# A recurrent block with routed experts on eight cores: stage borders without GpSimd's drain, splits and scatters placed anew, and the down product two groups behind

## The chip, the cores and the metric

The kernel runs on the 8 cores of one Trainium2 chip. Each core has five engines that run their own instruction streams and meet at semaphores: PE (TensorE, matrix products), DVE (VectorE), ACT (ScalarE), POOL (GpSimd) and SP (SyncE, here only a queue for transfers). The metric is the device time of one execution in microseconds, of the slowest core; less is better. The cores share no data: each works on one sequence of the batch.

## The reference, cut to what matters

The input is 8 sequences of 1024 tokens with 128 channels. Per token it is normalised, goes through two state-space branches (one forward, one over the reversed sequence) and through a mixture of 160 experts of which each token takes 8; the two results are multiplied and added to the input.

```python
xn = _layernorm(x, axis=-1)
s = _L0_attn_ref(xn, ...)             # (out_f + out_b[:, ::-1]) * 0.5
g = _silu(_L0_ffn_ref(xn, ...))
x = x + s * g

# _mamba2, one direction: projection, 4-tap convolution with SiLU, recurrence, gate, RMS norm, projection
h = h * dA[..., None, None] + (dt_t[..., None] * x_t)[..., None] * B_t[:, None, None, :]
y_t = jnp.einsum('bhpn,bn->bhp', h, C_t)
y = y * _silu(z)
y = y * rsqrt(mean(y * y) + 1e-05) * norm_w

# _L0_ffn_ref: sigmoid router, 8 of 160 experts, weights normalised and scaled
h1 = silu(einsum('th,eih->eti', x, w_gate))
routed = einsum('eti,ehi->th', h1 * combine.T[:, :, None], w_down)
shared = silu(x @ w_gate_shared.T) @ w_down_shared.T
```

## The kernel before

A core works through six stages, each a `Block` of its own: every engine has its program in it, and at its end all five meet in a barrier before the next stage's programs start. In the plain form of `Block` POOL also drains its own transfer queue (the software queue of the profile) at that border.

1. `route` (L128 on) normalises the tokens, computes the router's logits and the top 8, and from counts a slot for each of the 8192 (token, expert) pairs, so that pairs of the same two experts lie in rounds of 128 slots; four rounds are a group of 512 slots. SP fills the slot table in DRAM with zeros in 18 transfers. POOL then begins to scatter.
2. `prepare` (L456 on) computes decays and small tables, loads the gate weights in four chunks into `gate_stage`, sums their magnitudes on ACT (L620) for a power-of-two scale, and computes the shared expert.
3. `run_ssm` for the first of four super-steps (L740 on), with all eight convolutions of it as a prologue. SP loads the down weights.
4. `run_experts` (L1092 on): for each group SP loads 512 slots, PE turns them (L1219), ACT copies them (L1274), PE makes the up product with three fp16 products per round (L1241 to L1243), ACT applies SiLU (L1282), DVE masks the rows of the other expert (L1317), PE makes the down product in fp32 (L1250), ACT copies it (L1289) and POOL stores it (L1198). Beside it run convolutions for the second super-step (four pairs, one every five groups: L700, L712, L725, L733) and 64 small DVE operations that pick the weights (L1306, three per group). `LAG` says how many groups the down product is behind the up product; `NHIDDEN` is the number of buffers between SiLU and down product. On core 0 there are 29 groups; groups beyond the sure 16 stand in `If`s on a register, `total`.
5. `run_ssm` for the other three super-steps, with POOL fetching the experts' rows of tiles 0 to 5 (L102, 48 fetches) and adding those of tiles 0 to 3 (L117).
6. `write_out` (L1342 on): tiles 4 to 7 are added up by DVE (L1406), the RMS factor is a power on POOL (L1378), and `finish` (L1409) multiplies, adds the input, and SP stores. POOL fetches tiles 6 and 7 (L1373); a fetch of tile 7 waits for the addition of the same row of tile 6.

**The scatters.** There are 64, each an indirect transfer on POOL (L95) of one row of 512 bytes per partition, each followed by a `pause`, a small memset with a wait (L85 to L89). `m.scatter_cuts` (L1492) says which are issued in which stage: 0 and 1 in `route`, 2 to 16 in `prepare`, 17 to 63 in the first `run_ssm`. The experts' stage waits for all of them (L1186).

**The splits.** The gate weights are needed as two fp16 parts. For each of 8 pieces ACT writes the high part (`split_high`, L446) and then DVE the low part (`split_low`, L452). `EARLY_PIECES` = 4 of them are done at the end of `prepare` (L605, L632), the other four in the convolution prologue of the first `run_ssm` (L1514, with j from -4 to -1).

The order on each engine is the order in which the program text issues it; no scheduler moves anything. In the experts' stage the steps are written as `step(g)` per engine:

```python
def step(g):            # PE
    turn(g + 1)
    up(g)
    if g >= LAG:
        down(g - LAG)
```

## Time and profile before

| what | us |
|---|---|
| median of three runs | 381.59 (380.92 to 385.08) |
| profiled execution | 383.01 |
| span of core 0 in it, the slowest | 381.2 |
| spans of the other cores | 371.1 to 379.9 |
| route, until POOL's second scatter is over | 0 to 42.7 |
| prepare | 44.0 to 80.2 |
| first state-space stage: arithmetic / scatters end | 124 / 159.4 |
| experts: SP's first load to ACT's last copy | 163.7 to 251.0 |
| second state-space stage | 258.1 to 335.7 |
| output | 339.9 to 381.2 |

A row of a timeline gives the start in us from the span's start, the time that it lasted (of all of its instructions where there are several), engine and line, what is written and read, the count, and in brackets the idle time of the engine before it with what ended it. An arrow to another engine's queue (PEq, POOLq) at a stage's start means the barrier. Busy shares over the whole span say little here, since each stage has another limit: POOL is busy for 54% of the span, DVE for 60%, PE for 52%. TensorE's granted clock is given as a share of 2.4 GHz.

### The profile page before, as it was taken

Reading aid. Unit: us, or ns where it says so; the run is one execution under the profiler, and the core shown is the slowest. Engines: PE = TensorE matmul, PEld = TensorE weight load, DVE = VectorE, ACT = ScalarE, POOL = GpSimd, SP = SyncE. Lnnn points to the kernel's source line nnn. Section 1 sums busy time; section 2 is a strip of 40 time slices with the busy share of each in tenths; the row PEclk is TensorE's granted clock in tenths of the full one; section 3 lists DMA queues with packets and bytes.
Section 4 is the critical chain, followed back from the end, with each engine's and each line's share of the span. In section 5 each row is a group of like instructions: output and inputs, shape, how many; then the busy total and the mean of one; then the engine's idle time right before and its main releaser. Section 6 shows DMA issues by size and latency. Waiting matters only on the chain. (4 is left out here: it accounts for less than half of the span.)

```text
span 381.2 us, 5600 instructions; the slowest of 8 cores (371.1 to 381.2 us)
## 1 busy us (share of the span) xinstructions
PE 198.6 (52%) x1537; PEld 165.4 (43%) x1537; DVE 227.2 (60%) x736; ACT 177.3 (47%) x401; POOL 207.0 (54%) x303
## 2 busy tenths in 40 slices
PE   0763301435697000049988989929879878810000
PEld 0551000422486000048877878927767667700000
DVE  3687544579865000018797895416999997602752
ACT  1500125866544000027788788924677777412000
POOL 4500688148888888601322323317878889848064
PEclk9966555555689555559999999986999999965555
DMA  6999298039511111154566556621111111121111
GB/s 183 331 320 337 69 289 319 21 84 341 209 41 43 41 41 41 34 165 140 171 192 193 168 172 219 220 89 31 47 43 38 39 44 42 42 66 45 49 41 35
DMA packets 35574, 48.03 MB, mean 126 GB/s; under 512 B 5236, under 2 KB 25588, under 8 KB 34516
## 3 DMA queue, kind: packets, MB, share of 16 engines
q1 hardware_dynamic: 26980, 30.25, 26.0%
q0 software_dynamic: 6416, 16.00, 13.3%
q10 hardware_dynamic: 2144, 1.37, 1.5%
q8 instruction: 15, 0.25, 0.3%
q14 instruction: 19, 0.16, 0.2%
HBM read 25.77 MB, written 21.84 MB: 125 GB/s over the span
## 5 line engine op out<-in xcount | busy, mean ns | idle before, releaser
L95 POOL DMA_INDIRECT token_slots<-x_parts,slot x64 | 67.3, 1051 | 56.3 <-issue 24.2
L102 POOL DMA_INDIRECT gate_stage<-token_slots,slot x64 | 61.9, 966 | 35.5 <-DVE moe L1406 12.3
L1198 POOL DMA_DIRECT2D token_slots<-gate_stage x29 | 21.9, 756 | 70.7 <-ACT gate_stage L1289 70.7
L1274 ACT ACTIVATE gate_stage<-ex_xt_ps 128x1024 f16<-128x1024 f16 x31 | 31.7, 1026 | 47.9 <-PE ex_xt_ps L1219 47.9
L1306 DVE SCALAR_TENSOR_TENSOR gate_stage<-code,picked 128x160 f32<-128x160 f32 x64 | 21.2, 380 | 42.9 <-PEq L748 42.9
L1317 DVE SCALAR_TENSOR_TENSOR gate_stage<-place,bound,gate_stage 128x128 f32<-128x128 f32 x116 | 33.0, 347 | 21.2 <-ACT gate_stage L1282 20.9
L1219 PE MATMUL ex_xt_ps<-ident,gate_stage 128*128 128x128 f16 x248 | 19.9, 227 | 43.2 <-DMA gate_stage<-token_slots 43.2
L1219 PEld LDWEIGHTS ex_xt_ps<-ident,gate_stage 128*128 128x128 f16 x248 | 17.3, 102 | 44.6 <-issue 43.6
L1250 PE MATMUL ex_y_ps<-wd,gate_stage 128*128 x232 | 33.1, 286 | 6.2 <-DVE gate_stage L1317 5.9
L1250 PEld LDWEIGHTS ex_y_ps<-wd,gate_stage 128*128 128x128 f32 x232 | 28.1, 191 | 9.3 <-issue 9.1
L88 POOL MEMSET rest<- 128x256 f32 x88 | 28.7, 327 | 0.1
L700 PE MATMUL s_u_ps<-xt,w_in 128*128 128x259 f32 x48 | 18.4, 520 | 15.5 <-DVE s_conv_sums L725 7.0
L1029 DVE TENSOR_TENSOR_SCAN s_reach<-s_decay_ps,ident 128x512 f32<-128x512 f32 x16 | 19.5, 1216 | 10.3 <-PE s_decay_ps L842 10.3
L1241 PE MATMUL ex_up_ps<-gate_stage,wg 128*128 128x128 f16 x120 | 24.1, 225 | 1.1 <-ACT gate_stage L1274 1.1
L1243 PE MATMUL ex_up_ps<-gate_stage,wg 128*128 128x128 f16 x120 | 24.2, 225 | 0.0
L1242 PE MATMUL ex_up_ps<-gate_stage,wg 128*128 128x128 f16 x120 | 23.8, 222 | 0.0
L1289 ACT ACTIVATE gate_stage<-ex_y_ps 128x512 f32<-128x512 f32 x29 | 17.4, 601 | 9.0 <-PE ex_y_ps L1250 8.9
L1282 ACT ACTIVATE gate_stage<-ex_up_ps,gate_back 128x512 f32<-128x512 f32 x30 | 20.9, 697 | 0.7 <-PE ex_up_ps L1243 0.7
L725 DVE SCALAR_TENSOR_TENSOR picked<-s_u_ps,conv_w,picked 128x256 f32<-128x256 f32 x48 | 19.5, 474 | 0.0
L700 PEld LDWEIGHTS s_u_ps<-xt,w_in 128*128 128x128 f32 x48 | 10.5, 245 | 20.6 <-DVE s_conv_sums L725 9.2
L1406 DVE SCALAR_TENSOR_TENSOR moe<-gate_stage,pick_w,moe 128x128 f32<-128x128 f32 x32 | 11.2, 350 | 9.5 <-DMA gate_stage<-token_slots,slot 7.2
L620 ACT ACTIVATE out<-gate_stage 128x2560 bf16<-128x2560 f32 x4 | 9.3, 2336 | 14.1 <-DMA gate_stage<-in_w_gate_dram 14.1
(237 smaller groups left out, 560.0 us busy)
## 6 DMA issues: line engine op xcount, KB each, us to landing
token_slots<-zero SPq DMA_DIRECT2D x18, 512.0 KB, 13.2
gate_stage<-token_slots SPq DMA_DIRECT2D x33, 256.0 KB, 3.1
token_slots<-gate_stage POOLq DMA_DIRECT2D x29, 256.0 KB, 3.2
gate_stage<-in_w_gate_dram SPq DMA_DIRECT2D x4, 1280.0 KB, 17.0
wd<-in_w_down_dram SPq DMA_DIRECT2D x4, 1280.0 KB, 15.0
token_slots<-x_parts,slot POOLq DMA_INDIRECT x64, 2.2
gate_stage<-token_slots,slot POOLq DMA_INDIRECT x64, 2.6
wg<-in_x_dram SPq DMA_DIRECT2D x2, 256.0 KB, 5.1
```

Source lines behind the costliest of these rows:

```text
L88: nc.gpsimd.memset(m.rest[:], 0.0).then_inc(m.rested, 1)
L95: nc.gpsimd.indirect_dma_start(out=m.dram.slots, out_offset=bass.IndirectOffsetOnAxis(ap=m.slot[:, k:k + 1], axis=0), in_=m.x_parts[:, k / ...
L102: nc.gpsimd.indirect_dma_start(out=m.fetched[:, k, :], out_offset=None, in_=m.dram.slot_out, in_offset=bass.IndirectOffsetOnAxis(ap=m.slot ...
L700: nc.tensor.matmul(self.u_ps[T % 2][:], m.w_in[:, d, cols], m.xt[:, at:at + SS + NCONV - 1], start=True, stop=True).then_inc(self.S["u_rea ...
L1198: pool.dma_start(rows(m.dram.slot_out, k), y[k % NY][:]).then_inc(stored[k % NY], 16)
L1219: last = nc.tensor.transpose(xt_ps[g % 2][:, s, P * c:P * (c + 1)], x_in[g % NX][:, c, DM * s:DM * (s + 1)], m.ident16[:])
L1241: nc.tensor.matmul(out, weights(m.wg_hi, at), xh, start=True, stop=False)
L1242: nc.tensor.matmul(out, weights(m.wg_hi, at), xl, start=False, stop=False)
L1243: last = nc.tensor.matmul(out, weights(m.wg_lo, at), xh, start=False, stop=True)
L1250: last = nc.tensor.matmul(y_ps[g % 2][:, P * c:P * (c + 1)], hidden[g % NHIDDEN][:, c, :], weights(m.wd, at), start=True, stop=True)
L1274: nc.scalar.activation(x_t[g % 2][:].rearrange("p s t -> p (s t)"), xt_ps[g % 2][:].rearrange("p s t -> p (s t)"), ACT.Copy).then_inc(S["x ...
L1317: last = nc.vector.scalar_tensor_tensor(hidden[g % NHIDDEN][:, c, :], m.place[:], m.bound[:, n:n + 1], raw[g % NHIDDEN][:, c, :], ALU.is_l ...
```

## The change

Six edits, in one diff:

- All six `Block`s (five places in the text, since `run_ssm` is used twice) are opened with `no_gpsimd_drain=True`: a border is then semaphores alone, and POOL doesn't drain its queue there.
- `EARLY_PIECES` is gone. Of the 8 pieces none is split in `prepare`; pieces 0 to 3 take the places in the convolution prologue, pieces 4 to 7 go beside the four units of the first super-step (`split` is called with j from -4 to 3).
- `scatter_cuts` goes from (2, 17) to (2, 22): 20 scatters in `prepare` and 42 in the first `run_ssm`, instead of 15 and 47.
- ACT's four sums in `prepare` all stand behind the decay's exponential; two stood ahead of it.
- `LAG` goes from 1 to 2 and `NHIDDEN` from 2 to 3. Each engine's loop in the experts' stage then runs one step more.
- In `write_out` DVE adds up tiles 4 and 5 first, ahead of its wait for the RMS factor, and then finishes six tiles; and POOL computes the factor after its first fetch, not after its fifth.

```diff
--- before.py
+++ after.py
@@ -58,13 +58,12 @@
 REST = 256
 
 
-LAG, NX = 1, 4
+LAG, NX = 2, 4
 
 NCH = 4
 CH = NE * INTER // NCH
 PIECES = 2 * NCH
 
-EARLY_PIECES = 4
 ZERO = GROUP * DM
 
 ZGROUPS = 2
@@ -172,7 +171,7 @@
                  "parts_hi parts_lo logits_ready logits_done dt_ready dt_copied dt_stored probs_done mask_done counts_ready "
                  "rank_ready step consts pool_step table_ready pair_done bound_in bound_ready slots_done")
         S = {n: sem(n) for n in names.split()}
-        block = ctx.enter_context(nc.Block())
+        block = ctx.enter_context(nc.Block(no_gpsimd_drain=True))
 
         def half(t, h):
             return t[:, TPB * h:TPB * (h + 1), :]
@@ -495,7 +494,7 @@
-        block = ctx.enter_context(nc.Block())
+        block = ctx.enter_context(nc.Block(no_gpsimd_drain=True))
@@ -602,8 +601,6 @@
             bound_powers(0, 1)
             V.tensor_scalar(m.gate_back[:], pow2[:], 1.0 / (XSCALE * SUM_TOP), None, ALU.mult)
             V.tensor_scalar(up[:], up[:], SUM_TOP, None, ALU.mult).then_inc(S["scaled"], 1)
-            for i in range(EARLY_PIECES):
-                split_low(nc, m, i, dve)
 
         @block.scalar
         def _(act):
@@ -620,18 +617,13 @@
                     nc.scalar.activation(magnitudes, chunk(m.gate_stage, c), ACT.Abs,
                                          accum_out=part_sum[:, c:c + 1]).then_inc(S["summed"], 1)
 
-            sums(0, NCH // 2)
             act.wait_ge(S["dt_done"], 1)
             act.wait_ge(S["a_done"], 2)
             nc.scalar.activation(decay[:], dt[:], ACT.Exp, scale=a_neg[:, 0:1]).then_inc(S["decay_done"], 1)
-            sums(NCH // 2, NCH)
+            sums(0, NCH)
             for h in range(NBLK):
                 act.wait_ge(S["hs_ready"], h + 1)
                 nc.scalar.activation(hs[:, BLK * h:BLK * (h + 1)], hs_ps[h][:], ACT.Silu).then_inc(S["hs_done"], 1)
-
-            act.wait_ge(S["scaled"], 1)
-            for i in range(EARLY_PIECES):
-                split_high(nc, m, i, act)
 
             for h in range(NBLK):
                 act.wait_ge(S["sh_ready"], h + 1)
@@ -786,7 +778,7 @@
-        block = ctx.enter_context(nc.Block())
+        block = ctx.enter_context(nc.Block(no_gpsimd_drain=True))
@@ -1101,7 +1093,7 @@
         def ps(name, shape, dt=F32):
             return ctx.enter_context(nc.psum_tensor("ex_" + name, shape, dt))
 
-        NY, NHIDDEN, HITS, CONV_STEP = 3, 2, TOP, 5
+        NY, NHIDDEN, HITS, CONV_STEP = 3, 3, TOP, 5
 
         used = [0]
 
@@ -1125,7 +1117,7 @@
-        block = ctx.enter_context(nc.Block())
+        block = ctx.enter_context(nc.Block(no_gpsimd_drain=True))
@@ -1352,7 +1344,7 @@
-        block = ctx.enter_context(nc.Block())
+        block = ctx.enter_context(nc.Block(no_gpsimd_drain=True))
@@ -1371,7 +1363,7 @@
                     if j > LATE[0]:
                         pool.wait_ge(S["summed"], TOP * (j - 1 - TILES_ADDED) + k + 1)
                     fetch(nc, m, TOP * j + k, m.landed[k])
-                    if j == LATE[0] and k == TOP // 2:
+                    if j == LATE[0] and k == 0:
                         G.tensor_tensor(mean_eps[:], m.mean_sq[:].rearrange("p d n -> p (d n)"),
                                         m.eps[:].broadcast_to([P, 2 * TILES]), ALU.add).then_inc(S["eps_done"], 1)
                         pool.wait_ge(S["eps_done"], 1)
@@ -1412,6 +1404,9 @@
                 dve.wait_ge(S["gated_done"], j + 1)
                 V.tensor_tensor(res[:, j, :], both[:, j, :], x_sb[:, j, :], ALU.add).then_inc(S["res_done"], 1)
 
+            for j in range(TILES_ADDED, TILES_BESIDE):
+                for k in range(TOP):
+                    add_row(j, k)
             dve.wait_ge(S["rms_done"], 1)
             for j in range(TILES):
                 dve.wait_ge(S["forward_done"], j + 1)
@@ -1419,9 +1414,9 @@
                                        ALU.mult, ALU.add).then_inc(S["both_done"], 1)
             dve.wait_ge(S["both_done"], TILES)
             dve.wait_ge(S["x_loaded"], 16)
-            for j in range(TILES_ADDED):
+            for j in range(TILES_BESIDE):
                 finish(j)
-            for j in range(TILES_ADDED, TILES):
+            for j in range(TILES_BESIDE, TILES):
                 for k in range(TOP):
                     add_row(j, k)
                 finish(j)
@@ -1489,7 +1484,7 @@
         m.gathered = [sem(f"gathered{j}") for j in range(TILES_BESIDE)]
 
         m.landed = [sem(f"landed{n}") for n in range(TOP)]
-        m.scatter_cuts = (2, 17)
+        m.scatter_cuts = (2, 22)
 
         with ExitStack() as early:
 
@@ -1513,8 +1508,7 @@
 
         def split(j, part, eng):
 
-            if j < 0:
-                part(nc, m, PIECES + j, eng)
+            part(nc, m, 4 + j, eng)
 
         m.conv_out = {}
         m.conv_sems = {n: sem("conv_" + n) for n in "u_ready tap0_done tap1_done tap2_done tap3_done out_done".split()}
```

**ACT at the end of `prepare` and the start of the first state-space stage.** L620 (in the change L617) are the sums, L446 the high parts, L638 (L630) the copies of the shared expert; the branches are the border. Before:

```order
L620 ACTIVATE out,pr_part_sum<-gate_stage 128x2560 x2
L626 ACTIVATE pr_decay<-pr_dt,pr_a_neg 64x128
L620 ACTIVATE out,pr_part_sum<-gate_stage 128x2560 x2
L630 ACT_TABLE_LOAD
L630 ACTIVATE pr_hs<-pr_hs_ps 64x512 x2
L446 ACTIVATE wg<-gate_stage,up 128x1280 x4
L638 ACTIVATE moe<-pr_sh_ps 128x512 x2
L458 UNCONDITIONAL_BRANCH
L935 UNCONDITIONAL_BRANCH
```

And with the change:

```order
L622 ACTIVATE pr_decay<-pr_dt,pr_a_neg 64x128
L617 ACTIVATE out,pr_part_sum<-gate_stage 128x2560 x4
L626 ACT_TABLE_LOAD
L626 ACTIVATE pr_hs<-pr_hs_ps 64x512 x2
L630 ACTIVATE moe<-pr_sh_ps 128x512 x2
L457 UNCONDITIONAL_BRANCH
L927 UNCONDITIONAL_BRANCH
```

The four splits have left the stage and one sum pair stands behind the decay.

**POOL in the output stage**, from the border on. L102 (L101) are fetches, L1375 and L1378 (L1367 and L1370) the RMS factor, L88 (L87) the pauses of tile 7. Before:

```order
L102 DMA gate_stage<-token_slots,slot 128x128 x5
L1375 TENSOR_TENSOR wo_mean_eps<-mean_sq,eps 128x16
L1378 TENSOR_TENSOR wo_rms<-wo_mean_eps,minus_half 128x16
L102 DMA gate_stage<-token_slots,slot 128x128 x4
L88 MEMSET rest 128x256
```

With the change:

```order
L101 DMA gate_stage<-token_slots,slot 128x128
L1367 TENSOR_TENSOR wo_mean_eps<-mean_sq,eps 128x16
L1370 TENSOR_TENSOR wo_rms<-wo_mean_eps,minus_half 128x16
L101 DMA gate_stage<-token_slots,slot 128x128 x8
L87 MEMSET rest 128x256
```

Four fetches have moved behind the power; the ninth fetch, the first of tile 7, is in the same place. On DVE the sixteen additions of tiles 4 and 5 now stand first in the stage, as the diff shows.

## Rows read from the trace of the kernel before

**Rows 1.** Spans and clocks of the cores: us, mean granted TensorE clock

```profile
core 0: 381.2 us, clock 0.758
```

**Rows 2.** Busy us by stretch: PE, PEld, DVE, ACT, POOL, PEclk, DMA share, GB/s

```profile
124.00:159.40 35.40, 0.00 (x0) 0.00 (x0) 0.00 (x0) 0.00 (x0) 29.25 (x46) 0.51 0.12 41
```

**Rows 3.** POOL's timeline: start us, us, what, idle before it and its releaser

```profile
44.63 0.97 POOL L95 DMA_INDIRECT token_slots<-x_parts,slot  x1 [1.98 <-POOLq L130]
...
81.13 0.97 POOL L95 DMA_INDIRECT token_slots<-x_parts,slot  x1 [13.21 <-POOLq L458]
...
159.04 0.33 POOL L88 MEMSET rest<- 128x256 f32 x1
```

**Rows 4.** Timeline of DVE and POOL, a split and a scatter, columns alike

```profile
89.64 1.54 DVE L452 SCALAR_TENSOR_TENSOR wg<-gate_stage,up,wg 128x1280 f16<-128x1280 f32 x1
...
89.75 2.27 POOL L95 DMA_INDIRECT token_slots<-x_parts,slot  x1 [0.28 <-POOL rest L88]
```

**Rows 5.** Timeline of ACT and DVE, end of prepare and start of the next

```profile
71.70 1.07 ACT L630 ACTIVATE pr_hs<-pr_hs_ps 64x512 f32<-64x512 f32 x2
...
77.89 1.06 ACT L638 ACTIVATE moe<-pr_sh_ps 128x512 f32<-128x512 f32 x2
80.50 0.20 ACT L979 ACTIVATE s_warm<-minus_half 128x1 f32<-128x1 f32 x1 [1.56 <-PEq L458]
...
74.26 5.94 DVE L452 SCALAR_TENSOR_TENSOR wg<-gate_stage,up,wg 128x1280 f16<-128x1280 f32 x4 [1.43 <-ACT wg L446]
```

**Rows 6.** DMA issues, KB, median us to landing; SP's timeline at border 3

```profile
token_slots<-gate_stage POOLq DMA_DIRECT2D x29, 256.0 KB, 3.2
...
token_slots<-x_parts,slot POOLq DMA_INDIRECT x64, 2.2
...
163.74 9.64 SPq L1177 DMA_DIRECT2D gate_stage<-token_slots  x7
```

**Rows 7.** DVE's timeline in the experts' stage, the masks of single groups

```profile
203.16 1.14 DVE L1317 SCALAR_TENSOR_TENSOR gate_stage<-place,bound,gate_stage 128x128 f32<-128x128 f32 x4 [1.39 <-ACT gate_stage L1282]
...
209.54 1.13 DVE L1317 SCALAR_TENSOR_TENSOR gate_stage<-place,bound,gate_stage 128x128 f32<-128x128 f32 x4
...
212.29 1.13 DVE L1317 SCALAR_TENSOR_TENSOR gate_stage<-place,bound,gate_stage 128x128 f32<-128x128 f32 x4
...
214.26 1.13 DVE L1317 SCALAR_TENSOR_TENSOR gate_stage<-place,bound,gate_stage 128x128 f32<-128x128 f32 x4
...
217.71 1.14 DVE L1317 SCALAR_TENSOR_TENSOR gate_stage<-place,bound,gate_stage 128x128 f32<-128x128 f32 x4 [1.39 <-ACT gate_stage L1282]
...
241.26 1.14 DVE L1317 SCALAR_TENSOR_TENSOR gate_stage<-place,bound,gate_stage 128x128 f32<-128x128 f32 x4 [1.41 <-ACT gate_stage L1282]
243.33 1.14 DVE L1317 SCALAR_TENSOR_TENSOR gate_stage<-place,bound,gate_stage 128x128 f32<-128x128 f32 x4 [0.92 <-ACT gate_stage L1282]
245.86 1.14 DVE L1317 SCALAR_TENSOR_TENSOR gate_stage<-place,bound,gate_stage 128x128 f32<-128x128 f32 x4 [1.39 <-ACT gate_stage L1282]
```

**Rows 8.** Timeline of POOL and ACT at borders 4 and 5

```profile
251.27 0.75 POOL L1198 DMA_DIRECT2D token_slots<-gate_stage  x1 [1.31 <-ACT gate_stage L1289]
...
258.09 0.20 ACT L979 ACTIVATE s_warm<-minus_half 128x1 f32<-128x1 f32 x1 [7.11 <-PEq L1094]
...
340.56 0.96 POOL L102 DMA_INDIRECT gate_stage<-token_slots,slot  x1 [4.87 <-PEq L1344]
```

**Rows 9.** Timeline of POOL, then DVE, in the output stage

```profile
346.84 2.94 POOL L1378 TENSOR_TENSOR wo_rms<-wo_mean_eps,minus_half 128x16 f32<-128x16 f32 x1
...
364.31 1.01 POOL L102 DMA_INDIRECT gate_stage<-token_slots,slot  x1 [10.72 <-DVE moe L1406]
...
350.32 2.33 DVE L1418 SCALAR_TENSOR_TENSOR wo_both<-out,wo_rms,wo_both 128x128 f32<-128x128 f32 x8 [17.14 <-ACT wo_both L1389]
...
354.80 3.54 DVE L1406 SCALAR_TENSOR_TENSOR moe<-gate_stage,pick_w,moe 128x128 f32<-128x128 f32 x8
...
363.69 3.53 DVE L1406 SCALAR_TENSOR_TENSOR moe<-gate_stage,pick_w,moe 128x128 f32<-128x128 f32 x8
```
## The prediction

> **What bounds the kernel now.** I read the cores first: core 0 is the slowest, its span is 381.2 us [rows 1], and the profiled execution took 383.0 us, 1.4 above the median of the three runs (381.6). The sum is made on core 0 against 383.0, and 1.4 is taken off at the end. What this kernel's runs can tell from no change is about 1%.
>
> The table by stretches comes next. From 124.0 to 159.4 PE, DVE and ACT do nothing at all and only POOL works, at row scatters [rows 2]. So the first state-space stage does not end with its arithmetic but with the 64 scatters, one behind the other on POOL, and these are to be followed in POOL's rows [rows 3]. The third scatter starts at 44.63; the eighteenth starts at 81.13 after 13.21 us of idleness, so fifteen scatters filled 44.63 to 67.92. A scatter with its pause is 0.97 + 0.33 = 1.30, and the pitch is (23.29 - 1.30) / 14 = 1.57. The last pause ends at 159.37. The 47 scatters of this stage would take 46 x 1.57 + 1.30 = 73.5 us and take 78.24: 4.7 are lost. Where they are lost shows beside DVE: a low-part split (L452, 1.54 us) starts at 89.64, the scatter at 89.75 takes 2.27 instead of 0.97 [rows 4]; there are four such splits and four long scatters (1.73 and three of 2.27).
>
> In the prepare stage DVE ends last, with four splits from 74.26 to 80.20, and ACT opens the next stage at 80.50 [rows 5]. POOL had been idle for 12 us then, so its drain was over: 0.30 us is a border in which no drain shows, 0.93 until POOL's next scatter at 81.13. Where POOL arrives last the border is longer: 159.37 to SP's load at 163.74, 4.37 us with nothing busy [rows 3, 6].
>
> In the experts' stage I read DVE's masks, one row per group [rows 7]. Five groups take 217.71 - 203.16 = 14.55. With convolution taps a group fills DVE for 212.29 - 209.54 = 2.75, without them for 214.26 - 212.29 = 1.97; three and two in five groups make 12.2. The rest is DVE waiting for ACT's SiLU, while PE waits with the down product for the mask of the same step. Late groups alternate 2.07 and 2.53.
>
> In the output stage POOL's fetches for the last tile cannot start before tile 6 is being added: the fetch at 364.31 follows DVE's first addition of tile 6 at 363.69, after 10.72 us of idle POOL. Ahead of that addition DVE had waited 17.14 us for the power, then done everything of six tiles [rows 9].
>
> **The change, part by part.**
>
> *Border 1 and the scatters in prepare.* The second scatter's pause ends at 44.63 - 1.98 = 42.65. Without the drain POOL should start 0.93 later, at 43.6, and 20 scatters end at 43.6 + 19 x 1.57 + 1.30 = 74.7. The gate weights are issued 1.0 earlier too, since the border ends at 42.95 and not at 43.97. Does anything hold the stage longer? ACT's two SiLUs end at 72.77 now and the two copies take 1.06 [rows 5]; without the four splits and 1.0 earlier, with about a microsecond for the PE products between, ACT ends near 73.8. Moving the decay exponential ahead of the sums costs nothing: its cover is the wait for the first weight chunk. POOL is last, by little. Border 2 without drain: POOL's next scatter at 75.6.
>
> *The scatters beside the first state-space stage.* 42 are left: 41 x 1.57 + 1.30 = 65.7. The first four splits stand where four stood, in the same phase to the scatters: 4.7. Four more splits now fall into this stage. Below: 0, if they miss the starts of scatters. Above: 4 x 1.30 = 5.2, as the rows have it. A scatter was held when it would have started during a split; 1.54 of a pitch of 1.57 is nearly certain, and the mean hold then about half, 0.65 each: 2.6. The chain ends at 75.6 + 65.7 + 4.7 + 2.6 = 148.6, not 159.4: **-10.8**. ACT's and DVE's own additional 5 to 6 us for the eight moved splits lie in the 35.4 us in which both do nothing [rows 2].
> The Trainium skill (SBUF — State Buffer, Who interferes with whom) has a two-input VectorE operation block a GpSimd operation that reads SBUF, and infers that it leaves descriptor generation alone. By that inference the four splits would cost 0 and the sum be 2.6 us shorter; the rows at 89.64 and 89.75 say otherwise here, so the measured hold stands.
>
> *Border 3.* A scatter lands 2.2 us after its issue [rows 6], which is 0.9 after its pause; SP waits for that landing, and it is later than a border of 0.30. So 4.37 becomes about 1.0: **-3.4**.
>
> *The experts' stage.* PE no longer waits for this step's mask before it turns the next group; ACT gets its input earlier and DVE is the bound. Bounds for five groups: 14.55 (nothing gained) and 12.2 (DVE never waits). ACT and PE are nearly as full as DVE, so I take 12.9, not 12.2: 1.65 in each of four such cycles, 6.6. Seven late groups go from 2.30 to about 2.1, the short step: 1.3. One step is added, since turning, up product and SiLU run for one group past the end more: +2.1. Sum **-5.8**; ends 0 - 2.1 = +2.1 and 4 x 2.35 + 1.6 - 2.1 = -8.9.
>
> *Border 4.* The last store is issued at 251.27 and lands 3.2 later [rows 6], 254.5; ACT goes on at 258.09 [rows 8]. Upper end 3.6 - 0.3 = 3.3. Lower end 1.0, the drain of border 1. The other borders with many transfers behind them lose over 3, so **-3.0**. The second state-space stage is untouched.
>
> *Border 5.* 4.87 before POOL's next fetch [rows 8] becomes 0.93: **-3.9**.
>
> *The output stage*, in the times of before. DVE starts at about 340.0 with 16 additions (3.54 for 8, so 7.1): 347.1. The power runs after one fetch and not five; a fetch takes about 1.25 of the 6.28 that five and the small addition fill, so it ends at 349.8 - 5.0 = 344.8, ahead of DVE's need. Then 2.33 for eight tiles' backward parts and, with 2.15 for four finishes (352.65 to 354.80), 3.2 for six: 352.8 for the first addition of tile 6 instead of 363.69 [rows 9]. POOL, with eight fetches and the power in whatever order, is free at 364.31 - 10.72 = 353.6, and fetches at 353.8 instead of 364.31: **-10.5**. The 16.9 us after that fetch stay. An unknown is the power (2.94, both inputs in SBUF) beside DVE's additions: between 0 and 2.9 if it shuts DVE out; I take 0, as the power reads 16 columns only.
>
> **The sum:** 10.8 + 3.4 + 5.8 + 3.0 + 3.9 + 10.5 = 37.4. 383.0 - 37.4 = 345.6, less 1.4: **344.2 us**.
>
> **Rivals.**
> *A. The later down product gains nothing.* If PE's or ACT's issue sets the group step, not the mask, 5.8 falls away: 350.0. For it: late groups run at 2.30 though DVE has no side work. Against it: DVE waits 1.39 for SiLU [rows 7]. Chance 0.14.
> *B. The borders stay long: the change doesn't do what it says.* If the idle 4 us is the jump into the next stage's code, 1.0, 3.4, 3.0 and 3.9 fall away, 11.3: 355.5. The Trainium skill (Runtime: NRT & Kernel Launch, Instruction fetch mechanics) has a taken branch to a distant page wait for a fetch. Against it: the border at 80.20 was a jump too and took 0.30, with POOL idle before. Chance 0.08.
> *C. Slower: POOL's transfers pile up.* Now at most 48 row transfers stand between two drains, and the 48th is as quick as the first. Without drains all 64 scatters, 29 stores and 64 fetches follow each other; 80 row transfers on POOL's chain come after the 48th. If each waited for the landing of the one before, the pitch would go from 1.57 to 2.2 for 16 scatters and 2.6 for 64 fetches: 10 + 66 = 76, 420 us. It decides from 37.4 / 80 = 0.47 us each. Nothing shows such a stall, but nothing has tried it. Chance 0.04.
>
> **How the numbers follow.** Forecast 0.72, A 0.14, B 0.08, C 0.04, 0.02 for something else. The forecast's own range: the splits 2.6 either way, the experts down to -8.9 and up towards A, the power up to +2.9, border 4 +2.0: about 339 to 350. Reaching half into B it is **339 to 353**. Faster by over 1% are forecast, A and B: 0.95; slower 0.04; same 0.01.
>
> **What would show it.** POOL's scatters without a gap of more than 1 us from 43.6 to about 149; two to four long scatters beyond the first four; SP's first load 1 us after the last pause; five-group cycles near 12.9 with the idle before masks gone; ACT on 0.3 us after POOL's last instruction at the last border; the ninth fetch of the output stage 13 us after the first, not 23.75. Borders of 4 us show B, row transfers over 1.1 us after the 48th show C, masks 14.5 apart per five show A. Additions of the output stage that stop for 2.9 us would mean that the power shut DVE out.

## The result, and the profile after

Four executions of the changed kernel gave 344.59, 345.17, 347.97 and 362.31 us, median 346.57; the kernel before had a median of 383.33 beside them (380.92 to 387.32). The ratio is 0.909, 95% interval 0.900 to 0.918. In some executions, like the one of 362.31, the cores of one die take some per cent longer, whatever the kernel; ratios and the medians below leave them out, except where the text gives them. Forecast were 344.2 us and a range of 339 to 353. A second group of executions of the changed kernel gave a median of 346.0 and a ratio of 0.905.

The spans of the cores, as in [rows 1]:

```profile
core 0: 341.5 us, clock 0.788
...
core 5: 342.9 us, clock 0.776
core 6: 337.0 us, clock 0.776
```

Core 0 has lost 39.7 us of span. It was 1.3 us longer than any other core and is now behind cores 4 and 5; the slowest core has lost 38.3. Next to [rows 3], POOL at borders 1 and 2 and at the splits, and the last pause:

```profile
42.15 0.96 POOL L94 DMA_INDIRECT token_slots<-x_parts,slot  x1 [1.04 <-POOLq L129]
...
74.31 0.96 POOL L94 DMA_INDIRECT token_slots<-x_parts,slot  x1 [1.04 <-POOLq L457]
...
79.01 1.75 POOL L94 DMA_INDIRECT token_slots<-x_parts,slot  x1 [0.28 <-POOL rest L87]
...
82.93 2.27 POOL L94 DMA_INDIRECT token_slots<-x_parts,slot  x1 [0.28 <-POOL rest L87]
...
109.06 1.66 POOL L94 DMA_INDIRECT token_slots<-x_parts,slot  x1 [0.28 <-POOL rest L87]
...
146.75 0.33 POOL L87 MEMSET rest<- 128x256 f32 x1
```

The 13.21 of idleness in prepare is gone: from 42.15 the scatters run in one row, with 1.04 at each border. There are eight long ones. SP's first load and DVE's masks, as in [rows 6] and [rows 7], on core 0:

```profile
148.09 1.48 SPq L1169 DMA_DIRECT2D gate_stage<-token_slots  x3
```

```profile
186.53 1.14 DVE L1309 SCALAR_TENSOR_TENSOR gate_stage<-place,bound,gate_stage 128x128 f32<-128x128 f32 x4
...
199.58 1.14 DVE L1309 SCALAR_TENSOR_TENSOR gate_stage<-place,bound,gate_stage 128x128 f32<-128x128 f32 x4
...
217.35 1.14 DVE L1309 SCALAR_TENSOR_TENSOR gate_stage<-place,bound,gate_stage 128x128 f32<-128x128 f32 x4 [1.46 <-ACT gate_stage L1274]
219.42 1.14 DVE L1309 SCALAR_TENSOR_TENSOR gate_stage<-place,bound,gate_stage 128x128 f32<-128x128 f32 x4 [0.92 <-ACT gate_stage L1274]
221.76 1.14 DVE L1309 SCALAR_TENSOR_TENSOR gate_stage<-place,bound,gate_stage 128x128 f32<-128x128 f32 x4 [1.21 <-ACT gate_stage L1274]
```

Five groups take 199.58 - 186.53 = 13.05, and no mask in them has idle time ahead of it. Late groups take 2.07 and 2.34 in turn, and there DVE still waits for ACT. Borders 4 and 5 and the output stage, as in [rows 8] and [rows 9] (POOL, ACT; POOL; DVE):

```profile
229.38 0.75 POOL L1190 DMA_DIRECT2D token_slots<-gate_stage  x1 [1.60 <-ACT gate_stage L1281]
...
233.35 0.20 ACT L971 ACTIVATE s_warm<-minus_half 128x1 f32<-128x1 f32 x1 [4.27 <-PEq L1086]
```

```profile
309.35 0.96 POOL L101 DMA_INDIRECT gate_stage<-token_slots,slot  x1 [0.16 <-POOL moe L116]
310.33 0.46 POOL L116 TENSOR_TENSOR moe<-moe,gate_stage 128x128 f32<-128x128 f32 x1
310.95 0.96 POOL L101 DMA_INDIRECT gate_stage<-token_slots,slot  x1 [0.16 <-issue]
...
312.24 2.94 POOL L1370 TENSOR_TENSOR wo_rms<-wo_mean_eps,minus_half 128x16 f32<-128x16 f32 x1
...
324.47 0.95 POOL L101 DMA_INDIRECT gate_stage<-token_slots,slot  x1 [0.30 <-DVE moe L1398]
```

```profile
309.86 7.48 DVE L1398 SCALAR_TENSOR_TENSOR moe<-gate_stage,pick_w,moe 128x128 f32<-128x128 f32 x16 [3.58 <-PEq L740]
317.26 2.18 DVE L1413 SCALAR_TENSOR_TENSOR wo_both<-out,wo_rms,wo_both 128x128 f32<-128x128 f32 x8
...
322.72 3.54 DVE L1398 SCALAR_TENSOR_TENSOR moe<-gate_stage,pick_w,moe 128x128 f32<-128x128 f32 x8
```

The power lies wholly beside the additions, DVE goes on without idle time, and the ninth fetch starts 13.52 after the first. It starts 0.30 after the eighth ends, as the unpaused fetches before it do, and DVE's first addition of tile 6, at 322.72, was long under way: POOL, not DVE, now sets this piece.

### The profile page after: what moved, and what is told of

Read it like the earlier page. It is cut to its first block and busy times, and to the rows that moved or that the text cites. A ratio compares the mean times of both kernels' runs of the same rounds, so it can differ in the third digit from the quotient of the medians.

```text
span 342.9 us, 5583 instructions; the slowest of 8 cores (337.0 to 342.9 us)
## 1 busy us (share of the span) xinstructions
PE 198.3 (58%) x1529; PEld 165.8 (48%) x1529; DVE 226.2 (66%) x736; ACT 175.9 (51%) x400; POOL 209.9 (61%) x302
## 5 line engine op out<-in xcount | busy, mean ns | idle before, releaser
L94 POOL DMA_INDIRECT token_slots<-x_parts,slot x64 | 71.3, 1115 | 42.6 <-issue 24.2
L101 POOL DMA_INDIRECT gate_stage<-token_slots,slot x64 | 61.7, 964 | 18.8 <-issue 5.6
L1190 POOL DMA_DIRECT2D token_slots<-gate_stage x28 | 21.1, 754 | 60.2 <-ACT gate_stage L1281 57.3
L1242 PE MATMUL ex_y_ps<-wd,gate_stage 128*128 x224 | 31.8, 285 | 0.1
L87 POOL MEMSET rest<- 128x256 f32 x88 | 28.6, 325 | 0.1
L1242 PEld LDWEIGHTS ex_y_ps<-wd,gate_stage 128*128 128x128 f32 x224 | 27.2, 191 | 1.6 <-issue 0.3
L692 PE MATMUL s_u_ps<-xt,w_in 128*128 128x259 f32 x48 | 19.2, 540 | 11.5 <-DVE s_conv_sums L717 7.1
L1233 PE MATMUL ex_up_ps<-gate_stage,wg 128*128 128x128 f16 x120 | 23.7, 224 | 2.4 <-ACT gate_stage L1266 2.3
L1235 PE MATMUL ex_up_ps<-gate_stage,wg 128*128 128x128 f16 x120 | 23.8, 225 | 0.0
L1234 PE MATMUL ex_up_ps<-gate_stage,wg 128*128 128x128 f16 x120 | 23.5, 222 | 0.0
L717 DVE SCALAR_TENSOR_TENSOR picked<-s_u_ps,conv_w,picked 128x256 f32<-128x256 f32 x48 | 19.5, 473 | 0.0
L717 DVE SCALAR_TENSOR_TENSOR s_conv_sums<-s_u_ps,conv_w,s_conv_sums 128x256 f32<-128x256 f32 x24 | 10.1, 478 | 8.4 <-ACT s_conv_sums L704 8.1
## 6 DMA issues: line engine op xcount, KB each, us to landing
token_slots<-zero SPq DMA_DIRECT2D x18, 512.0 KB, 12.5
```

What stands on the lines that cost most here:

```text
L87: nc.gpsimd.memset(m.rest[:], 0.0).then_inc(m.rested, 1)
L94: nc.gpsimd.indirect_dma_start(out=m.dram.slots, out_offset=bass.IndirectOffsetOnAxis(ap=m.slot[:, k:k + 1], axis=0), in_=m.x_parts[:, k / ...
L101: nc.gpsimd.indirect_dma_start(out=m.fetched[:, k, :], out_offset=None, in_=m.dram.slot_out, in_offset=bass.IndirectOffsetOnAxis(ap=m.slot ...
L692: nc.tensor.matmul(self.u_ps[T % 2][:], m.w_in[:, d, cols], m.xt[:, at:at + SS + NCONV - 1], start=True, stop=True).then_inc(self.S["u_rea ...
L717: nc.vector.scalar_tensor_tensor(acc, self.u_ps[T % 2][:, at:at + SS], m.conv_w[:, d, g, tap:tap + 1], acc, ALU.mult, ALU.add).then_inc(se ...
L1233: nc.tensor.matmul(out, weights(m.wg_hi, at), xh, start=True, stop=False)
```

## The experiments

Differences are given against the changed kernel: 345.7 us, the median of six executions in two groups. Since the slowest core changes from one execution to the next, the difference in the mean of the cores' spans stands beside it (the mean is 340.3 for the changed kernel, 375.1 for the one before). Where all cores are averaged, the changed kernel is taken from its two profiled executions.

**1. The drains back.**

```diff
-        block = ctx.enter_context(nc.Block(no_gpsimd_drain=True))
+        block = ctx.enter_context(nc.Block())          # all five places
```

> The changed kernel with the plain form of all borders, so that POOL drains its queue there again. Forecast's theory (the visible border is POOL's drain, in full only where POOL arrives last, and longer the more transfers lie behind it): border 1 +0.9, border 2 now shows a drain too because POOL arrives last there (+1 to +3.5 with 20 transfers behind it), border 3 +3.4, border 4 +2.9, border 5 +3.9 to +4.7; total +11 to +15 us over the changed kernel. Rival B (the long border is the jump into the next stage's code): +0, every border as in the changed kernel. Rival C (transfers pile up without drains): the scatters, stores and fetches of this kernel would be shorter than those of the changed one (below 0.97 us or the pitch below 1.57), and the total less than +11 or negative.

Measured: 358.25, +12.5 (mean of the cores +12.5), ratio to before 0.939 (0.934 to 0.944). POOL at borders 1 and 2, ACT at border 4, POOL at border 5, core 0:

```profile
43.71 0.97 POOL L94 DMA_INDIRECT token_slots<-x_parts,slot  x1 [1.98 <-POOLq L129]
...
77.61 0.96 POOL L94 DMA_INDIRECT token_slots<-x_parts,slot  x1 [2.78 <-POOLq L457]
```

```profile
243.94 0.20 ACT L971 ACTIVATE s_warm<-minus_half 128x1 f32<-128x1 f32 x1 [6.83 <-PEq L1086]
```

```profile
326.57 1.04 POOL L101 DMA_INDIRECT gate_stage<-token_slots,slot  x1 [4.87 <-PEq L1336]
```

Against the changed kernel the drain costs 0.94 behind 2 transfers, 1.7 behind 20, 2.9 behind 42 (SP's first load is 3.95 after the last pause, not 1.01), 2.6 behind 29 stores, 4.7 (core 5: 3.6) behind 48 fetches. For the three borders behind scatters that is some 0.8 and 0.05 per transfer since the last drain; the stores and the fetches cost 0.3 to 1.5 more than this line gives. The sum, 11.8 to 12.9, is the whole difference. Rival B is out, and C finds no support: a scatter takes 0.96 with and without drains.

**2. The same in the kernel before, and nothing else.**

> The kernel before with borders without drain and nothing else. By the prediction's own terms: border 1 -1.0, border 3 -3.4, border 4 -3.0, border 5 -3.9, the border after prepare 0 since POOL had been idle for long there: -11.3; border 5 was -4.7 on core 0 of the changed kernel, so up to -12. Rival (the drains' part depends on the rest of the change): outside -10 to -13.

Measured: 369.05, ratio 0.968 (0.962 to 0.974). Against the kernel before in the same group of runs (381.2) this is -12.1, in the mean of the cores -10.7. Within what was expected. So one argument of `Block`, in five places, is worth a third of the change.

**3. The down product one group behind.**

```diff
-LAG, NX = 2, 4
+LAG, NX = 1, 4
-        NY, NHIDDEN, HITS, CONV_STEP = 3, 3, TOP, 5
+        NY, NHIDDEN, HITS, CONV_STEP = 3, 2, TOP, 5
```

> The changed kernel with the down product one group behind again (LAG 1, NHIDDEN 2). Forecast's theory: masks five groups apart return from about 13 to 14.5, idle time of DVE before the masks back at about 1.4 every second group, the experts' stage 5.8 to 6.3 us longer and the kernel +5.8 to +6.3. Rival A (the step comes from PE's or ACT's issue, and the stage got faster because its border and memory traffic changed): +0, or even -2.1 because the added step falls away.

Measured: 350.98, +5.3 (mean +5.3). The masks on core 0:

```profile
188.36 1.14 DVE L1309 SCALAR_TENSOR_TENSOR gate_stage<-place,bound,gate_stage 128x128 f32<-128x128 f32 x4 [1.33 <-ACT gate_stage L1274]
...
202.91 1.14 DVE L1309 SCALAR_TENSOR_TENSOR gate_stage<-place,bound,gate_stage 128x128 f32<-128x128 f32 x4 [1.39 <-ACT gate_stage L1274]
```

The cycle is 14.55 again and the idle time of 1.39 is back. On core 0 the stage, from SP's first load to the last store, takes 87.28 and not 81.29. Rival A is out.

**4. The output stage as before.**

```diff
-                    if j == LATE[0] and k == 0:
+                    if j == LATE[0] and k == TOP // 2:
-            for j in range(TILES_ADDED, TILES_BESIDE):
-                for k in range(TOP):
-                    add_row(j, k)
-            for j in range(TILES_BESIDE):             # finish; the late tiles likewise
+            for j in range(TILES_ADDED):
```

> The changed kernel with the output stage as before: tiles 4 and 5 are added after the wait for the power, and the power stands behind the fifth fetch. Forecast's theory: first to ninth fetch back from 13.5 to 23.7, kernel +10.2 to +10.5, all in that stage. Rival (the stage got faster because POOL's fetches start without a drained queue, the order of DVE hardly counts): +3 or less.

Measured: 355.2, +9.5 (mean +9.3). First to ninth fetch takes 23.75 again, DVE waits before its backward parts:

```profile
322.98 2.32 DVE L1410 SCALAR_TENSOR_TENSOR wo_both<-out,wo_rms,wo_both 128x128 f32<-128x128 f32 x8 [12.96 <-ACT wo_both L1381]
```

Over the eight cores, first to ninth fetch takes 23.66 on average and not 13.5, so the stage gives all of it; the 0.7 to 1.0 that is missing in the whole is smaller than the interval of the ratio (0.927 to 0.936).

**5. Fifteen scatters in prepare.**

```diff
-        m.scatter_cuts = (2, 22)
+        m.scatter_cuts = (2, 17)
```

> The changed kernel with 15 scatters in prepare instead of 20, 47 beside the first state-space stage. Theory (POOL's chain of scatters sets the end of the first state-space stage, and prepare now has room for 20): POOL idles 7 to 8 us at the end of prepare, prepare ends at about 73.4, the last scatter 7.3 to 7.8 later, kernel +7 to +8. Rival (scatters beside prepare's DVE and ACT work cost as much as they spare later): +3 or less, with shorter chains in the first state-space stage or an earlier end of prepare.

Measured: 351.19, +5.5 (mean +4.8), less than expected. Core 0 behaves as told (the first scatter after prepare below; last scatter 7.0 to 8.5 later):

```profile
74.24 0.96 POOL L94 DMA_INDIRECT token_slots<-x_parts,slot  x1 [8.27 <-POOLq L457]
```

But over the eight cores prepare now ends at 72.5 on average, with 20 scatters at 74.3 to 74.8, and the last scatter comes 5.6 later. On the cores whose weights come early, ACT is done before 73 and the later of the twenty hold the stage up. The prediction saw only core 0, whose ACT was among the late ones there (its sums end at 70.58 in the kernel before, on cores 1, 2, 4 and 6 at 66.2 to 66.6).

**6. Four splits in prepare again.**

```diff
+            for i in range(4):                         # in prepare, DVE; ACT likewise
+                split_low(nc, m, i, dve)
-            part(nc, m, 4 + j, eng)
+            if j < 0:
+                part(nc, m, PIECES + j, eng)
```

> The changed kernel with four of the eight pieces split in prepare again, in the place before, while 20 scatters stay in prepare. Theory (eight moved operations lengthen prepare by 5 to 6 us while POOL, whose scatters are over at 73, idles; the four splits in the first state-space stage cost 2.5 to 3.5 in held scatters): prepare ends at 79 to 80 instead of 73.7, the chain of scatters ends 5.5 to 6 later less 2.5 to 3.5 for the holds that go: kernel +2 to +3.5. Rival (the moved splits don't hold scatters to speak of): +5.5 to +6.

Measured: 345.26, -0.4 (mean 0.0): both expectations missed. Averaged over the cores prepare ends at 77.1, not 74.5; the scatters behind prepare are held for 4.7 us together (their time beyond 1.00 each), not 7.2; so the last scatter starts at 146.8, where it starts without the edit. On core 0 ACT, here and then in the changed kernel, shows why prepare grows by so little:

```profile
68.01 5.12 ACT L445 ACTIVATE wg<-gate_stage,up 128x1280 f16<-128x1280 f32 x4
73.03 1.05 ACT L636 ACTIVATE moe<-pr_sh_ps 128x512 f32<-128x512 f32 x2
```

```profile
68.82 0.60 ACT L630 ACTIVATE moe<-pr_sh_ps 128x512 f32<-128x512 f32 x1 [1.68 <-PE pr_sh_ps L661]
70.53 0.60 ACT L630 ACTIVATE moe<-pr_sh_ps 128x512 f32<-128x512 f32 x1 [1.11 <-PE pr_sh_ps L661]
```

The high parts fill the time in which ACT otherwise waits for PE's products (1.68 and 1.11), which leaves 5.12 - 2.79 = 2.3 of them, and POOL is busy until 73.3 anyway. What prepare gains by the moved splits, 2.6, they cost again in held scatters, 2.5. So moving the splits gave nothing here; the five more scatters (experiment 5) gave what there was.

**7. A low part with one large SBUF operand.** The low parts are then scaled copies and not remainders, so the output is not the reference's, and only the times count.

```diff
-    nc.vector.scalar_tensor_tensor(piece(m.wg_lo, i), piece(m.gate_stage, i), m.up[:, 0:1], piece(m.wg_hi, i),
-                                   ALU.mult, ALU.subtract).then_inc(m.low_done, 1)
+    nc.vector.tensor_scalar(piece(m.wg_lo, i), piece(m.gate_stage, i), m.up[:, 0:1], 0.0, ALU.mult, ALU.add,
+                            accum_out=m.scrap[:, i:i + 1]).then_inc(m.low_done, 1)
```

> The changed kernel with the low-part split replaced by an operation of one SBUF operand and the same size (a scaled copy with an accumulated sum; the gate weights' low parts are then copies and not remainders, so the output is not the reference's). Theory of the prediction (a scatter that would start while DVE reads two SBUF operands waits until the split is over): if it is the second operand that holds it, the eight long scatters (1.7 to 2.3 us) come down to 0.97, the last scatter ends 7 to 8 us earlier and the kernel is 7 to 8 us faster than the changed one. Rival 1 (any DVE operation of this size on SBUF holds the scatter): the scatters stay long, no change. Rival 2 (DVE's and ACT's writes of fp16 parts have nothing to do with it, the long scatters come from ACT's high part that runs just before): no change either, but then the long scatters stand beside ACT's operation and not beside DVE's.

Measured: 339.5, -6.2 (mean -6.3). DVE and POOL at the first of them:

```profile
78.49 1.53 DVE L451 TENSOR_SCALAR_CACHE_REDUCE wg<-gate_stage,up 128x1280 f16<-128x1280 f32 x1
...
79.12 0.96 POOL L94 DMA_INDIRECT token_slots<-x_parts,slot  x1 [0.28 <-POOL rest L87]
```

As long an operation, right across the start of a scatter, and the scatter takes 0.96. The held time, averaged over the cores, goes from 7.2 to 0.2, the last scatter starts 7.1 earlier. The edit also changes the kind of the operation, and the changed kernel shows that the kind is not what holds a scatter. On its core 0, DVE and POOL, at the first split and just behind it:

```profile
78.38 1.54 DVE L451 SCALAR_TENSOR_TENSOR wg<-gate_stage,up,wg 128x1280 f16<-128x1280 f32 x1
...
80.86 2.05 DVE L717 SCALAR_TENSOR_TENSOR s_conv_sums<-s_u_ps,conv_w,s_conv_sums 128x256 f32<-128x256 f32 x5 [0.38 <-ACT s_conv_sums L704]
```

```profile
79.01 1.75 POOL L94 DMA_INDIRECT token_slots<-x_parts,slot  x1 [0.28 <-POOL rest L87]
...
81.36 0.96 POOL L94 DMA_INDIRECT token_slots<-x_parts,slot  x1 [0.28 <-POOL rest L87]
```

The taps of the convolution (L717) are the same kind of operation, but one of their two large operands (`s_u_ps`) lies in PSUM, TensorE's output memory, and the scatter in their midst takes 0.96, as do those at 85.81 and 90.25. So the second large operand in SBUF is what holds it. The Trainium skill (SBUF — State Buffer, Who interferes with whom) has an operation with at most one SBUF input, outside certain two-port modes, leave GpSimd alone; this trace agrees, with 0.96 beside an operation of 1.53. Its inference that descriptor generation is untouched by a two-input operation does not hold for these transfers: 1.22 to 2.27 beside one on core 0, against 0.96.

**8. The split in four operations.**

```diff
-    nc.vector.scalar_tensor_tensor(piece(m.wg_lo, i), ...)    # the one operation
+    n = CH // 8
+    for q in range(4 * i, 4 * i + 4):
+        a, b = q * n, (q + 1) * n
+        last = nc.vector.scalar_tensor_tensor(m.wg_lo[:, a:b], m.gate_stage[:, a:b], m.up[:, 0:1], m.wg_hi[:, a:b],
+                                              ALU.mult, ALU.subtract)
```

> The changed kernel with each low-part split cut into four operations of 320 columns, the same work on the same operands. Theory (a scatter that wants to start beside a DVE operation of two SBUF operands waits until that one operation is over, not until DVE is idle): the wait shrinks from up to 1.3 to at most 0.4 to 0.5 us, the eight long scatters go from 1.7 to 2.3 down to 1.4 at most, the last scatter ends 4 to 6 earlier, kernel -4 to -6. Rival (the hold lasts as long as such operations follow each other, or it is met several times within one scatter): the scatters stay at 1.7 to 2.3 and nothing changes.

Measured: 339.87, -5.8 (mean -5.4), ratio 0.891 (0.885 to 0.896). DVE, then POOL:

```profile
81.24 1.93 DVE L454 SCALAR_TENSOR_TENSOR wg<-gate_stage,up,wg 128x320 f16<-128x320 f32 x4
```

```profile
81.87 1.22 POOL L94 DMA_INDIRECT token_slots<-x_parts,slot  x1 [0.28 <-POOL rest L87]
```

The scatter starts in the midst of 1.93 us of such operations and is over before they are: it slips in between two of them. DVE pays 0.4 per split, the held time falls from 7.2 to 1.5.

**9. A pause behind every second scatter, and a short pause behind each.**

```diff
-        pause(nc, m, pool)
+        if k % 2 or k + 1 == last:
+            pause(nc, m, pool)
```

> The changed kernel with a pause behind every second scatter only. Theory (the chain of 64 scatters at a pitch of 0.97 + 0.28 + 0.33 = 1.57 ends the first state-space stage; the pause is plain time on POOL): a scatter without pause saves the memset of 0.33 and perhaps the 0.28 of waiting: mean pitch 1.3 to 1.4, 30 such places in the two stages, of which 20 count after prepare (prepare ends at 73.4 by ACT anyway): last scatter 4 to 7 us earlier, kernel -4 to -7. Rival (without pauses the transfers pile up and a scatter waits for the queue): a scatter behind another without pause takes as much longer as the pause was, no change or slower.

Measured: 338.9 and 339.4, but also twice 352, where core 5 takes 350, so whether this is faster stays unclear (0.887 from the two shorter ones alone). In the execution of 338.9 the last scatter starts 12 us earlier (134.95 over all cores), yet core 5 loads only at 146.21. Its PE and ACT in that stretch:

```profile
119.10 1.22 PE L893 MATMUL s_o_ps<-w_out,s_later 128*128 128x128 f32 x4 [7.94 <-ACT s_later L963]
...
137.64 1.23 PE L893 MATMUL s_o_ps<-w_out,s_later 128*128 128x128 f32 x4 [10.71 <-issue]
```

```profile
118.66 0.38 ACT L963 ACTIVATE s_later<-s_o_ps 128x256 f32<-128x256 f32 x1 [6.49 <-remote]
```

The arithmetic, which is over at about 122 in the changed kernel, ends at 145.8 there, and at 140.6 on core 7. A further run asked what the pause protects:

```diff
-    nc.gpsimd.memset(m.rest[:], 0.0).then_inc(m.rested, 1)
+    nc.gpsimd.memset(m.rest[:, 0:1], 0.0).then_inc(m.rested, 1)
```

> The changed kernel with the pause's memset on one column instead of 256: every scatter is still followed by an instruction with a wait, but a short one. With half of the pauses left out, engines that compute beside the scatters stood still for 5 to 10 us on some cores. Theory 1 (what protects them is the time that POOL leaves between two scatters, 0.6 us): the pitch falls from 1.57 to about 1.3, and the long waits of 5 to 10 us in the first state-space stage come back on some cores; kernel -4 to -8, some cores later than others. Theory 2 (what protects them is the wait after each scatter, however short): pitch 1.3, no such waits, last scatter 0.25 x 42 + 2 = 10 to 13 earlier, kernel -10 or better. Rival (the pitch cannot fall, the queue needs the time): pitch 1.5 or more, no change.

Measured: 354.75 (353.6 to 364.1, six executions), 9 us slower where both theories had it 4 us faster or more. In all six, cores 0 to 3 take 320 to 329 us and cores 4, 5 and 7 take 334 to 362:

```profile
die 0 (median of its cores): 324.6 us, clock 0.796
die 1 (median of its cores): 344.6 us, clock 0.778
```

The pitch is 1.35, and the long waits are there (ACT on core 5 stands still for 32.6 us, "remote"), though each scatter still has its wait. So theory 2 is out, and theory 1 fits; it is not shown, for two reasons. The kernel before, run beside it on the same chip, had a core of 5 to 7 at 385 to 399 us in four of its seven executions, so how much of the 354.75 the edit causes is not settled; that core 5 and core 7 also stood still in experiment 9, on another chip, speaks for the spacing. And what the engines wait for is open. POOL's transfers take only 13.5% of the DMA engines' time from 100 to 130 on core 5, 10.4% and 11.0% with full pauses, so it is not their throughput; and no packet of code is loaded there between 80 and 140, so a slow one isn't seen either.

**10. What the runs pointed to, together:** the splits of experiment 8, no pauses from the fifty-first scatter on, about when the arithmetic is over, and none between the fetches of the last tile.

```diff
+PAUSED = 50
-        pause(nc, m, pool)
+        if k < PAUSED or k + 1 == last:
+            pause(nc, m, pool)
-                    elif j > LATE[0]:
-                        pause(nc, m, pool)             # write_out
```

> The changed kernel with the splits in four operations each, no pause behind the scatters from the fifty-first on (the arithmetic of the first state-space stage is over then), and no pause between the fetches of the last tile. Theory: 4 to 6 for the splits, 13 pauses x 0.30 = 3.9 for the scatters, 7 x 0.3 = 2.1 for the fetches: -10 to -12, about 335 us. Rival (a pause is time that POOL or its queue needs anyway): the pitch of the scatters and fetches without pause stays at 1.57, -4 to -6 at most; and if a scatter without pauses disturbs the engines that still compute, waits of several us appear on some cores.

Measured: 334.13 (331.6 to 336.2), -11.6 (mean -11.8), ratio to before 0.875 (0.867 to 0.883). Scatters and fetches without pause follow each other in 1.26 on core 0; two scatters:

```profile
124.53 0.96 POOL L95 DMA_INDIRECT token_slots<-x_parts,slot  x1 [0.31 <-issue]
125.79 0.96 POOL L95 DMA_INDIRECT token_slots<-x_parts,slot  x1 [0.30 <-issue]
```

In the profiled execution the arithmetic of the first state-space stage shows no wait over 3.4 us on any core. This is the fastest version, faster than both kernels.

## Why the prediction was right

By its own steps, core 0 before and after, forecast behind it:

| step | measured | forecast |
|---|---|---|
| scatters' chain ends (159.37 to 147.08) | -12.3, of it -1.45 a third scatter at 42.15, not 43.6 | -10.8 |
| border 3 (4.37 to 1.01) | -3.4 | -3.4 |
| experts, first load to last store (87.53 to 81.29) | -6.2; core 5 -5.4 | -5.8 |
| border 4 (6.82 to 3.97 from last store to ACT) | -2.9 | -3.0 |
| second state-space stage | -0.2 | 0 |
| border 5 (48th to 49th fetch start, 6.31 to 1.60) | -4.7; core 5 -3.6 | -3.9 |
| output, first to ninth fetch | -10.2 | -10.5 |

- **The borders.** Right: experiments 1 and 2 show that the drain is the whole of the long borders. The row of the border that POOL had reached early (0.30) was the right one to price a border without drain by.
- **The scatters.** The end of the chain hit to 0.1 after the start is taken out; that start is chance, since on core 0 it lies anywhere from 41.2 to 44.2 in the profiled kernels without drains. The step "42 are left" stood on POOL being last in prepare "by little"; it was last on all eight cores, where POOL stands idle for 1.04 at that border. On core 0 ACT ended at 71.13, not 73.8, as the weights came earlier than in the execution before. The step for the first splits (4.7, as before) held: 4.7. **The term for the new splits** was sized by a chance of a half; measured were 2.5 on core 0, 3.5 on core 5, so that 2.6 was hit on core 0 is partly luck. All eight splits met a scatter, on all eight cores of this execution, as a pitch of 1.57 against 1.54 made nearly certain; a mean over the chances of the phase was sound, a better forecast would have taken the hold of each from the phase.
- **The experts.** The forecast cycle of 12.9 was 13.05. The late groups missed: 2.10 was taken, measured are 2.20, since DVE still waits 0.9 to 1.5 for ACT there; it is ACT that fills the group then. With 71 instead of 76.7 between first and last mask, the step as a whole was 0.4 better on core 0 than taken, and 0.4 worse on core 5.
- **Border 5** was undersized by 0.8 on core 0: the step took 0.93 between POOL's instructions, the bound of a border that another engine reached last. At this border POOL arrives last, and goes on after 0.16. On core 5, where ACT arrives last, the two fetch starts lie 2.73 apart.
- **The output stage.** The power cost the additions 0.4 (7.48 for 16, against 2 x 3.54), near the end 0 of the range 0 to 2.9. (The prediction's 347.1, 2.33 and 3.2 make 352.6 and not 352.8; nothing hangs on it, since POOL was to be free only at 353.6.)
- **The total.** The sum of 37.4 was made on core 0, which lost 39.7. The time is that of the slowest core: by the ratio, 0.909 of 381.59 is 346.9, a loss of 34.7, and the mean of the cores' spans lost 34.8. The step that did not hold is that core 0 would stay the slowest: the cores before started their last scatter between 153.6 and 158.1, and core 0 was the last of them; after, they did so between 145.7 and 148.1. What the change gained on it in prepare, it could not gain on the cores whose weights had come earlier: over all cores the last scatter starts 8.9 earlier, not 12.3. Nor is it core 0's nature to be late: in experiment 2, whose stage prepare is the one of before, its sums end at 65.97 and not at 70.58, and its last scatter starts at 153.39. The profile that the prediction was made on had caught core 0 with late weights.

Rival A is excluded by experiment 3, B by 1 and 2, and of C no trace showed anything, nor did the drains of experiment 1 make the transfers quicker: the last fetches take 0.95 to 1.08.

## What to carry to other kernels

Where POOL issues transfers by itself and reaches a stage's end last, price its drain by the number of transfers since the last one, and leave it out if semaphores already tell what landed. An operation of DVE with two large SBUF operands beside POOL's indirect transfers can cost nearly its own length on POOL (1.31 for one of 1.54 here); cutting it into short ones gives most of that back. Before a serial chain is tightened, look on every core, not only on the slowest, at what else then becomes last. And where POOL's transfers are moved closer together while others compute, as in experiment 9, look at every core for engines that stand still.

## What the runs showed of the hardware that was not expected

- The drain grows with the number of transfers behind it (0.9 behind 2, 1.7 behind 20, 2.9 behind 42 scatters), though a scatter lands 2.2 us after its issue, so that all but the last one or two had landed.
- With indirect transfers at a pitch of 1.35 engines on cores 4, 5 and 7 stood still for 5 to 33 us at a time, with a pitch of 1.23 and 1.57 in turn those on cores 5 and 7 for 6 to 11; on cores 0 to 3 none did. In the profiled executions with a pause behind every scatter of that stretch the longest wait is 4.3 us. The cause is open.
- A held scatter ends 0.84 after the operation that held it, whether it takes 1.22 or 2.27 in all (78.38 + 1.54 = 79.92 to 79.01 + 1.75 = 80.76 in the rows of experiment 7). This is nearly its full 0.96, so it is held near its start. Where the operation begins within a scatter, it can pass with less: on core 6 one of 102.76 takes 1.24 and ends before the operation of 103.08 does.
